# Encoder attention on one core: where the second score half of the tile ahead stands in TensorE's order

## What was changed

In each tile TensorE's order was bank 0, half 0, bank 1, half 1, bank 2, product. It becomes bank 0, half 0, bank 1, bank 2, half 1, product. The same instructions are issued, with the same waits.

```diff
 LOOPED = 5
+A_BEHIND = (0, 2)
 BAND_AT = {1: (0,), 2: (1, 2)}
...
                     for c in range(NE):
                         if with_b:
                             exponents(u, j, t, c)
-                        if ahead and c < NH:
-                            first_pass(va, ja, ta, c)
+                        if ahead and c in A_BEHIND:
+                            first_pass(va, ja, ta, A_BEHIND.index(c))
                     if with_b:
                         if t > 0:
                             multiply(u, j, t - 1)
```

## The program it belongs to

```python
def _mha(xq, xkv, w_in, b_in, w_out, b_out, bias):     # bias = relative position, clipped at 128
    ...
    scores = jnp.einsum('bhqd,bhkd->bhqk', q, k) / jnp.sqrt(jnp.asarray(hd, xq.dtype))
    scores = scores + bias[None]
    attn = jax.nn.softmax(scores, axis=-1)
    out = jnp.einsum('bhqk,bhkd->bhqd', attn, v)
```

## Where the time went without the edit

| | |
|---|---|
| time, median of 3 runs | 4701.76 us (4696.64 to 4701.94) |
| the profiled execution | 4700.18 us, span 4698.5 us, mean granted clock 0.945 |
| TensorE matmuls (PE) busy | 4300.2 us, 92% of the span |
| VectorE (DVE) busy | 3548.1 us, 76% |
| ScalarE (ACT) busy | 3016.7 us, 64% |
| maxima, L698 (DVE) | 3072 times, 932 ns each |
| exponents, L839 (ACT) | 4608 times, 572 ns each |

### Its profile

How to read it: one execution, slowest core, us unless ns; L and a number is a source line. 1 busy time by engine, 2 the same in 40 slices (tenths; PEclk the granted TensorE clock), 3 DMA queues, 4 the chain that set the end, 5 groups by cost and what they waited for, 6 DMA issues and landing times. The chain is left out here.

```text
span 4698.5 us, 186208 instructions
## 1 busy us (share of the span) xinstructions
PE 4300.2 (92%) x70882; PEld 2323.6 (49%) x70882; DVE 3548.1 (76%) x7490; ACT 3016.7 (64%) x5440; POOL 1338.2 (28%) x2280
## 2 busy tenths in 40 slices
PE   5669999999999999999999999999978885799968
PEld 1225555555555555555555555555534434534436
DVE  6678988898898988999899899989942225577522
ACT  2337877887887887888788788878854331134422
POOL 5633232332323323233232332323212213200000
PEclk7779999999999999999999999999989996699978
DMA  5531112111111111111112111111113323111012
GB/s 152 158 84 48 42 43 51 38 46 48 42 48 38 48 45 41 48 42 48 40 43 51 40 44 45 45 46 37 40 56 120 111 75 78 41 27 28 21 42 67
DMA packets 204082, 259.58 MB, mean 55 GB/s; under 512 B 120971, under 2 KB 162363, under 8 KB 203070
## 3 DMA queue, kind: packets, MB, share of 16 engines
q0 software_dynamic: 90816, 144.62, 11.9%
q1 hardware_dynamic: 112502, 103.86, 8.0%
HBM read 183.82 MB, written 61.86 MB: 52 GB/s over the span
## 5 line engine op out<-in xcount | busy, mean ns | idle before, releaser
L698 DVE CUSTOM_DVE_ANT_0 a_ps<-a_ps,strip 121x722 f32<-121x722 f32 (+1 forms) x3072 | 2746.6, 932 | 333.2 <-PE a_ps L750 239.3
L839 ACT ACTIVATE probs<-b_ps 121x482 f32<-121x482 f32 (+3 forms) x4608 | 2474.7, 572 | 666.3 <-PE b_ps L768 363.7
L765 PE MATMUL b_ps<-queries,keys 111*32 111x482 bf16 (+3 forms) x18432 | 1789.3, 368 | 41.8 <-PE o_ps L779 40.1
L750 PE MATMUL a_ps<-keys,queries 108*32 108x361 bf16 (+1 forms) x24576 | 1536.1, 322 | 48.2 <-DMA v_in<-d_v 26.8
L779 PE MATMUL o_ps<-probs,values 121*32 121x361 f32 x12288 | 1221.2, 467 | 0.4 <-ACT probs L839 0.4
L750 PEld LDWEIGHTS a_ps<-keys,queries 108*32 108x32 bf16 (+1 forms) x24576 | 562.3, 96 | 638.9 <-DVE tops L698 369.0
L765 PEld LDWEIGHTS b_ps<-queries,keys 111*32 111x32 bf16 (+1 forms) x18432 | 541.7, 96 | 513.7 <-ACT probs L839 272.0
L768 PE MATMUL b_ps<-band,ident 96*32 96x284 bf16 (+43 forms) x8704 | 651.5, 246 | 0.4 <-issue 0.4
L585 POOL DMA_DIRECT2D queries<-d_qp x384 | 223.7, 583 | 1239.3 <-PEq L809 1185.6
L779 PEld LDWEIGHTS o_ps<-probs,values 121*32 121x32 f32 x12288 | 373.0, 111 | 167.1 <-ACT probs L839 1.0
L698 DVE DVE_READ_ACCUMULATOR2_ANT tops<- 121x1 f32 (+1 forms) x3072 | 433.6, 141 | 0.0
(11 more groups left out here) (268 smaller groups left out, 3265.6 us busy)
## 6 DMA issues: line engine op xcount, KB each, us to landing
band<-d_band POOLq DMA_DIRECT2D x128, 213.0 KB, 3.0
queries<-d_qp POOLq DMA_DIRECT2D x384, 67.7 KB, 2.6
keys<-d_kp POOLq DMA_DIRECT2D x384, 67.7 KB, 2.8
strip<-in_line POOLq DMA_DIRECT2D x45, 328.0 KB, 3.8
keys<-d_step POOLq DMA_DIRECT2D x128, 101.5 KB, 3.2
d_att<-result SPq DMA_DIRECT2D x512, 11.3 KB
d_vc<-c_vc SPq DMA_DIRECT2D x24, 257.1 KB
x_vals<-d_vc SPq DMA_DIRECT2D x8, 771.4 KB
```

The lines of the kernel that those rows point to most:

```text
L698: nc.vector.tensor_tensor_reduce(out=block_ps, in0=block_ps, in1=strip[i][0:rows, x0:x0 + HALF].rearrange("p (c x) -> p c x", c=2), scale= ...
L750: last = nc.tensor.matmul(a_ps[p:p + w, 2 * half + c, 0:KC], queries[j][0:A_ROWS, KT * t + p:KT * t + p + w], keys[j][0:A_ROWS, HALF * hal ...
L765: last = nc.tensor.matmul(b_ps[p:p + w, c, 0:QL[c]], keys[j][0:ROWS, KT * t + p:KT * t + p + w], queries[j][0:ROWS, QS[c]:QS[c] + QL[c]], ...
L839: nc.scalar.activation(probs[0:rows, t % 2, QS[c]:QS[c] + QL[c]], b_ps[0:rows, c, 0:QL[c]], ACT.Exp).then_inc(exp_out, 1)
```

## Timing with the edit

New time over old: 0.9873, so faster.

| | before | after |
|---|---|---|
| median of 4 runs each | 4699.68 us (4696.64 to 4701.94) | 4639.14 us (4637.98 to 4644.35) |
| span of the profiled execution | 4698.5 us | 4637.0 us |
| mean granted clock | 0.945 | 0.947 |

The ratio is 0.9873, with a 95% interval of 0.9858 to 0.9888: faster by 60.5 us, 1.3%. In the attention (the stretch from 1000 to 3000 us in both traces) the granted clock is 1.00 (2.4 GHz) before and after, so it is no clock effect.

A forecast was written before the change was run, and what follows sets the result against it. TensorE was taken as the bound, stalling 0.07 to 0.1 us in 5 or 6 of 12 tiles: 0.35 to 0.5 us a unit, times 128 units, 45 to 65 us. Taken as 50 us: 4652 us, range 4630 to 4690.

The forecast's parts named there:

- TensorE bounds the stretch, with small stalls: In the attention, TensorE's tiles follow with hardly a gap, VectorE and ScalarE wait every tile; some tiles stall 0.07 to 0.1 us.
- Where it stalls: TensorE at half 1, wherever bank 1 has little or no band work: 5 or 6 of 12 tiles, 0.07 to 0.1 us.
- The size: Stalls removed from TensorE: 0.35 to 0.5 us a unit, times 128 units, 45 to 65 us; 50 us taken.
- Just in time for VectorE: VectorE gets half 1 about 1.44 to 1.56 us after half 0 starts, against 1.54 when it is free.
- The way to the other side: Half 1 late for VectorE in most tiles, maxima slip 0.1 us, next half 0 waits: 4740 us; slower had chance 0.05.
- bank 2's exponent of the tile before is long done: On ScalarE, the exponent of the preceding tile's bank 2 has ended well before bank 2's new, earlier place; no size given.

## Looking back

### Why the prediction was right

**The main cause.** The kernel got 60.5 us faster (4699.68 to 4639.14) because TensorE no longer stalls in front of the second half of the first pass. Each half has one buffer, and the way to the release of half 1's buffer runs from half 0's matmuls (0.7 us to the start of its maximum) over VectorE's maximum of half 0 (0.84 us to the next start) to the maximum of half 1 (about 1.0 us with its read-out), some 2.6 us from half 0 to the next half 1. TensorE by its own work came by after about 2.5 us; with bank 2 put in front of half 1 it comes by after 2.71. Three results show it: with the order of before and each maximum cut from 722 to 600 columns the kernel took 4646.06 us, so shortening VectorE's part of the loop gives 55 of the 60 us without any reorder; with full work, and half 0 moved back by one bank as well, so that TensorE's own distance is 2.5 us again, it took 4703.36 us, the time of before (4701.5 on the same chip); and in the trace 974 weight loads that waited for a maximum (in 2000 us) became 61.

**TensorE bounds the stretch, with small stalls.** Right. The kernel after gained 4 us at most when the maxima were cut (4634.74 us), so about what TensorE's own work takes is left. That VectorE waits for TensorE in every tile was read wrong, and nothing was worked out from it: before, there were 450 such waits (142.3 us) in the some 970 tiles of 2000 us. ScalarE has 999, about one a tile.

**Where it stalls.** The prediction said in every tile whose bank 1 has little or no band work, five or six of 12, 0.07 to 0.1 us each. The number and the size came out. Measured from the start of one tile's product to the next, numbered 0 to 11 in a unit, five intervals lost 0.11, 0.07, 0.06, 0.11 and 0.08 us (1, 3, 6, 8 and 10). The places did not, so the right number is in part luck. Six intervals (0, 1, 8, 9, 10 and 11) have at most one band matmul in bank 1, and only three of them stall; the other two that stall, 3 and 6, have all four. What counts is the distance from half 0 to the next half 1, and three things enter it that the prediction left out.

- A stall lies behind half 0 of its own tile, and so inside the distance from that half 0 to the half 1 that follows in the next tile. In the kernel before, half 0 at 2014.51 is followed by a half 1 that stalls (2015.13), and the next half 1 then starts at 2017.12, 2.61 us after that half 0, when the maximum has just been read out. So the stall comes at most in every second tile: intervals of 2.08 and 1.98 us, 2.05 and 1.99, 2.16 and 1.99 stand beside each other.
- Band work in bank 0 pushes half 0 back and shortens the way. In interval 3, with the maxima cut and no stall left, it was 2.53 us (median) in spite of the four band matmuls in bank 1.
- VectorE has other work. In interval 6 it reduces a unit's maxima between the maximum of half 0 and that of half 1 (0.92 us from one to the other instead of 0.84), and half 1 starts 2.65 us after half 0, with all of bank 1's band work in front of it:

```profile
2008.50 0.49 PE L750 MATMUL a_ps<-keys,queries 108*32 108x361 bf16 x8
...
2010.04 0.17 DVE L705 TENSOR_REDUCE shift<-tops 121x12 f32<-121x24 f32 x1
...
2010.99 0.28 PE L768 MATMUL b_ps<-band,ident 96*32 96x211 bf16 x4
...
2011.15 0.12 PEld L750 LDWEIGHTS a_ps<-keys,queries 108*32 108x32 bf16 x8 [0.23 <-DVE tops L698]
```

**The size.** 50 us were forecast out of 45 to 65 worked out, and 60.5 measured. The term taken too small was the stall a unit: 50 us are 0.39 us in each of 128 units, and the intervals sum to 0.47. The five stalled ones gave 0.43, the rest is spread over the others. The sum has a slip too: six stalls of 0.1 us are 0.6 us a unit and not 0.5, so by its own terms it ends at 77 us and not at 65.

**Just in time for VectorE.** Right. Half 1 reaches VectorE later, and was forecast 1.44 to 1.56 us after half 0 against 1.54 when VectorE is free. After, the maximum of half 1 starts 0.83 to 0.87 us after that of half 0 in most tiles, where before it was 0.83 or 0.84, so it slips by 0.04 us at the most there (one tile of twelve has 0.92 in both kernels, with the reduction in between). The loop has 0.17 us to spare where it is tightest (half 1's maximum was read out at 2018.01, the next half 1 started at 2018.18).

**The way to the other side.** Half 1 late for VectorE, and half 0 waiting, with 4740 us. It did not happen at this place, but it stands one place further: with half 1 behind the product the kernel took 4728.77 us, 0.6% slower than before, and there half 0 waits for a maximum too (408.7 us of weight-load waits for both halves in 2000 us, against 20.2). Of the places tried the good one is thus one slot wide: 60 us are lost on its early side, 90 on its late side.

**ScalarE.** The prediction left it out, apart from saying that bank 2's exponent of the tile before is long done. Rightly: with the exponents cut from 572 to 506 ns the kernel before took 4699.88 us, against 4701.5 with them whole: no difference.

**How the rows mislead.** The page before gave 369.0 us of TensorE weight-load idle time behind the maxima:

```profile
L750 PEld LDWEIGHTS a_ps<-keys,queries 108*32 108x32 bf16 (+1 forms) x24576 | 562.3, 96 | 638.9 <-DVE tops L698 369.0
```

Only a part of it stood in the way: in 2000 us there were 215.3 us of such waits, while 81 units (2000 over 24.75) of 0.47 us make 38 us of real stall. The rest didn't move the matmuls' starts. The rows show how that can be. The weight load for half 0 comes at 2014.30, together with the first matmul of bank 0, which is ahead of it in program order, and half 0's own matmul follows at 2014.51:

```profile
2014.30 0.35 PEld L750 LDWEIGHTS a_ps<-keys,queries 108*32 108x32 bf16 x8 [0.16 <-DVE tops L698]
```

The Trainium skill (TensorE: Matmul & The Clock Gate, Architectural detail) says that TensorE can pull weight loads ahead of matmuls in flight. This trace agrees, by the two starts just given.

The sum has to be made from the distances of starts. The lengths can't give it: the page shows PE busy for 92% of the span before and 91% after, and matmuls of bank 0 are shown as 0.42 us long from 2014.30 while the next ones start at 2014.51. Perfetto Trace Analysis in the Trainium skill (Tensor Engine Instruction) warns that TensorE's end times are a model and not measured. No run here can show where a matmul really ended.

### What to carry to other kernels

When two engines pass single buffers round, write down the loop from issue to release with the distances of starts, and compare it with how long the busiest engine takes to come by again; if it comes by too early by 0.1 us, move independent work of that size in between, in the order of the engine that is the bound. Check the other direction of the hand-over in the same way, since the consumer has a latest time too. Of a wait on weight loads count only what shows in the distance between the matmuls' starts, here less than a fifth (38 of 215.3 us).

### What the runs showed beyond that

A stall of this kind heals itself for one tile: 2.08 and 1.98 us alternate, since the time lost lies between a half 0 and the next half 1 and counts towards the loop. So a fixed shortfall of 0.1 us costs at most half of what multiplying it by the number of tiles gives.

One interval kept some of its length whatever the order: interval 8 is 2.16 us before, 2.05 after and 2.01 with short maxima as well, but its median after is 1.98; a few units of the twenty have 2.12 to 2.15 us there and one has 2.87. That long one comes once in 16 units, which is one round of VectorE's loop in the code, and in the kernel before too (3.1 us). In it VectorE starts late, directly behind its transposition, the last work of a unit:

```profile
1832.33 0.54 PE L751 MATMUL a_ps<-keys,queries 108*32 108x361 bf16 x8
...
1832.78 0.27 DVE L712 STREAM_TRANSPOSE turned<-pieces 128x96 bf16<-128x96 bf16 x1
...
1834.14 0.92 DVE L699 CUSTOM_DVE_ANT_0 a_ps<-a_ps,strip 121x722 f32<-121x722 f32 x1 [1.09 <-PE a_ps L751]
...
1835.17 0.49 PE L751 MATMUL a_ps<-keys,queries 108*32 108x361 bf16 x8 [0.62 <-DVE tops L699]
```

The maximum of half 0 starts 1.81 us after half 0 instead of 0.7, so the wait for TensorE in brackets can't be what held it up, and TensorE's next half 0 waits behind it. The place in the code points to the turn of VectorE's loop; no run tried that.
